# Ten weight loads issued from ScalarE's queue instead of SyncE's, in a cross-attention, attention and expert block

## What was changed

The ten loads leave SyncE's program and are issued in ScalarE's, at steps 1 and 5 of pairs 5 to 7 and at step 1 of pairs 10 to 13, each ahead of what ScalarE does in that step. At step 1 that is the rounding of the third quarter of the pair before, at step 5 the rounding of the pair's first quarter. The loads themselves, and the semaphores that they raise, stay as they were.

```diff
-            def w_qkv_part(c, n):
-                cols = slice(n * D, (n + 1) * D)
-                sp.dma_start(w_qkv_s[:, c, cols], w_qkv[c * P:(c + 1) * P, cols]).then_inc(attn_w_in, 16)
-
-            def gu_part(e, c):
-                sp.dma_start(gu_a[:, e, c], gu_v[:, e, c]).then_inc(gu_in[e], 16)
...
             for a in range(PAIRS):
-                if a == G - 3:
-                    sp.wait_ge(wprime_pe, G)
-                if a == G + 2:
-
-                    sp.wait_ge(q_split_ready, G)
                 for q in range(4):
-                    if G - 3 <= a < G and q % 2 == 0:
-                        w_qkv_part(q // 2, a - G + 3)
-                    if G + 2 <= a < G + 6 and q == 0:
-                        gu_part((a - G - 2) // 2, a % 2)
                     for piece in range(2):
                         turn(a, q, piece)
...
                 for i in range(8):
                     at = 8 * m + i
+                    load_beside(m, i)
...
+            def load_beside(m, i):
+
+                if G - 3 <= m < G and i in (1, 5):
+                    if m == G - 3:
+                        act.wait_ge(wprime_pe, G)
+                    c, cols = i // 4, slice((m - G + 3) * D, (m - G + 4) * D)
+                    act.dma_start(w_qkv_s[:, c, cols], w_qkv[c * P:(c + 1) * P, cols]).then_inc(attn_w_in, 16)
+                if G + 2 <= m < G + 6 and i == 1:
+
+                    e, c = (m - G - 2) // 2, m % 2
+                    act.wait_ge(q_split_ready, G)
+                    act.dma_start(gu_a[:, e, c], gate_up[e, c * P:(c + 1) * P]).then_inc(gu_in[e], 16)
```

## What the kernel has to compute

```python
x = x + xattn(layernorm(x), ctx, mask, Wq, Wk, Wv, Wo)   # 16 heads, 8 kv heads of 128, 2048 keys in each row
x = x + attn(layernorm(x), w_qkv, w_out, q_gain)         # 16 heads of 16, causal, rotated and normed q, k
x = x + ffn(layernorm(x), router, gate_up, down)         # 8 experts, 2 chosen, width 256

def xattn(h, c):
    q, k, v = h @ Wq, c @ Wk, c @ Wv
    return softmax(q @ k.T / sqrt(128)) @ v @ Wo
def attn(x):
    q, k, v = split(x @ w_qkv)
    q, k = rope(unit(q)), rope(unit(k))                  # on every second head
    return softmax(causal(q @ k.T * gain)) @ v @ w_out
def ffn(h):
    gate, up = h @ gate_up[e] + bias                     # for each expert e
    y = (clip(up) + 1) * gate * sigmoid(1.702 * gate)
    return sum(score[e] * (y @ down[e] + bias))
```

## Where the time went without the edit

| what | before |
|---|---|
| time, median of 3 runs (lowest to highest) | 309.2 us (308.32 to 310.17) |
| profiled execution: its own time / its span | 310.22 us / 308.5 us |
| busy: TensorE matmul, VectorE, ScalarE, GpSimd | 94%, 75%, 71%, 59% of the span |
| chain that ended last: TensorE, VectorE, ScalarE, GpSimd, DMA, SyncE's queue | 61%, 10%, 10%, 6%, 5%, 1% |
| DMA queue q1 (SyncE's), share of 16 engines | 80.6% |
| one transpose: time in SyncE's queue; issue to landing | 1.29 us; 3.3 us (medians) |
| one w_qkv part / one gate_up part: issue to landing | 2.8 us / 3.2 us (medians) |
| ScalarE idle until VectorE's maximum, 85 to 128 us / 155 to 212 us | 5.0 us in 5 waits / 7.3 us in 4 waits |
| TensorE's multiplication with the context, waiting for a transpose, whole run | 4.1 us in 3 waits |

### Its profile

How to read it: one execution, slowest core, us unless ns; L and a number is a source line. 1 busy time by engine, 2 the same in 40 slices (tenths; PEclk the granted TensorE clock), 3 DMA queues, 4 the chain that set the end, 5 groups by cost and what they waited for, 6 DMA issues and landing times.

```text
span 308.5 us, 6008 instructions
## 1 busy us (share of the span) xinstructions
PE 288.8 (94%) x1938; PEld 219.9 (71%) x1938; DVE 231.0 (75%) x718; ACT 220.3 (71%) x415; POOL 180.9 (59%) x192
## 2 busy tenths in 40 slices
PE   7899999999999998979989979898999987899996
PEld 7587767777877775657656747575779866778894
DVE  4456997778899987757696796896587448886676
ACT  1716799987979899796887859799886225755642
POOL 3642677877889998595997869566775113000000
PEclk9999999999999999999999999999999999999999
DMA  6999869989999999999999997976999991000000
GB/s 220 404 419 341 155 124 149 180 164 141 170 152 180 191 171 194 174 197 189 174 205 170 210 185 140 195 134 116 167 168 186 273 380 59 2 2 2 0 17 18
DMA packets 144175, 51.84 MB, mean 168 GB/s; under 512 B 136584, under 2 KB 140176, under 8 KB 143376
## 3 DMA queue, kind: packets, MB, share of 16 engines
q1 hardware_dynamic: 143856, 51.20, 80.6%
q10 hardware_dynamic: 288, 0.26, 0.3%
HBM read 17.63 MB, written 0.26 MB: 58 GB/s over the span
## 4 chain that ended last, share of the span: by engine, by line
PE 61%; DVE 10%; ACT 10%; issue 6%; POOL 6%; DMA 5%; SPq 1%; DVEq 0%; ACTq 0%; POOLq 0%
PE ps L1190 7%; PE ps L1162 7%; PE ps L871 6%; PE ps L1192 6%; PE ps L1191 6%; PE ps L1164 6%; PE ps L1163 6%; POOL p L1043 4%; DVE scores L1474 3%; PE ps L1115 3%; PE ps L891 3%; DMA pT<-p 2%; DMA ctxT_s<-in_ctx_turned_dram 2%; ACT p L1273 2%; ACT scores L1266 2%
## 5 line engine op out<-in xcount | busy, mean ns | idle before, releaser
L1043 POOL TENSOR_TENSOR p<-scores,p 128x512 f16<-128x512 f32 x128 | 149.6, 1193 | 50.2 <-ACT p L1273 49.6
L1474 DVE CUSTOM_DVE_ANT_0 scores<-ps,mask_bias,row_max 128x512 f32<-128x512 f32 x96 | 71.8, 748 | 32.2 <-PE ps L1164 31.2
L1190 PE MATMUL ps<-pT,ctx_hi 128*128 128x256 f16 x256 | 70.2, 274 | 4.1 <-DMA pT<-p 4.1
L1192 PE MATMUL ps<-pT,ctx_lo 128*128 128x256 f16 x256 | 69.8, 273 | 0.0
L1191 PE MATMUL ps<-pT,ctx_hi 128*128 128x256 f16 x256 | 69.8, 273 | 0.0
L1273 ACT ACTIVATE p<-scores 128x1024 f16<-128x1024 f32 x64 | 67.7, 1057 | 1.8
L1162 PE MATMUL ps<-ctxT_hi,qs_hi 128*128 128x512 f32 (+1 forms) x128 | 56.7, 443 | 4.6 <-DVE row_max L1474 3.3
L1266 ACT ACTIVATE scores<-scores,neg_max,q_scale 128x1024 f32<-128x1024 f32 x32 | 39.6, 1238 | 16.3 <-DVE neg_max L1481 16.1
L1164 PE MATMUL ps<-ctxT_hi,qs_lo 128*128 128x512 f32 (+1 forms) x128 | 49.6, 387 | 0.0
L1163 PE MATMUL ps<-ctxT_lo,qs_hi 128*128 128x512 f32 (+1 forms) x128 | 49.4, 386 | 0.0
L1190 PEld LDWEIGHTS ps<-pT,ctx_hi 128*128 128x128 f16 x256 | 25.1, 98 | 25.8 <-issue 16.5
(11 more groups left out here) (188 smaller groups left out, 510.6 us busy)
## 6 DMA issues: line engine op xcount, KB each, us to landing
wq_s<-in_L_xattn_Wq_dram SPq DMA_DIRECT2D x4, 512.0 KB, 9.5
ctxT_s<-in_ctx_turned_dram SPq DMA_DIRECT2D x2, 1024.0 KB, 10.7
ctx_s<-in_ctx_dram SPq DMA_DIRECT2D x2, 1024.0 KB, 12.7
wo_s<-in_L_xattn_Wo_dram SPq DMA_DIRECT2D x2, 1024.0 KB, 15.4
pT<-p SPq DMA_TRANSPOSE x128, 3.3
gu_b<-_L_ffn_gate_up_proj_dram SPq DMA_DIRECT2D x4, 512.0 KB, 7.6
down_b__123<-in_L_ffn_down_proj_dram SPq DMA_DIRECT2D x6, 256.0 KB, 8.6
gu_a<-_L_ffn_gate_up_proj_dram SPq DMA_DIRECT2D x4, 256.0 KB, 3.1
```

The lines of the kernel that those rows point to most:

```text
L1043: last = pool.tensor_tensor(p16[:, q, 1, keys], scores[:, q // 2, q % 2 * QUARTER:(q % 2 + 1) * QUARTER][:, keys], p16[:, q, 0, keys], ALU ...
L1190: pe.matmul(u_bank, ch, hi, start=(kb == 0), stop=False)
L1192: mm = pe.matmul(u_bank, cl, hi, start=False, stop=(kb == KB - 1))
L1474: dve.tensor_tensor_reduce(scores[:, h, keys], bank(i % 2), mask_bias[:, b, keys], 1.0, row_max[:, par, i - 1:i] if i % 4 else -MASKED[b], ...
```

## Measured

Run time stayed within half a per cent, down by 0.48%.

The change makes the kernel slightly faster: 307.99 us (306.51 to 309.38, median of 16 runs) against 309.36 us before (308.32 to 311.67, 16 runs). The ratio is 0.9952, with a 95% interval of 0.9931 to 0.9973, so about 0.5%.

A forecast was written before the change was run, and what follows sets the result against it. It took no single engine to set the end in pairs 5 to 13, with a chain mostly through TensorE. Its terms, -0.6 us plus 0 to 1.2 us, summed to around nothing: 309.2 us, range 306.8 to 312.0 us.

The forecast's parts named there:

- What leaves SyncE's queue, about 6.1 us: SyncE's queue: ten load issues removed, six of 0.578 us and four of 0.647 us, together about 6.1 us.
- Most of it is already free: SyncE's queue, 90 to 215 us: loads issued ahead of its waits, 31.0 us in 34, cost the transposes nothing.
- The chain passes through one of the ten, 0.58 us: Load at 128.99 us in SyncE's queue: the only one of ten on the chain, all the old placement visibly costs, 0.58 us.
- ScalarE's new cost, 0 to 1.2 us: ScalarE's queue: ten added issues, estimated 3.5 to 6.1 us, mostly falling into slack; 0 to 1.2 us enters the sum.
- the upper end: ScalarE: two new loads directly ahead of chain roundings at 123.40 and 191.45 us, each costing up to 0.6 us.
- No term for contention: DMA engines: bytes and engines stay the same, so contention gets no term.
- The sum, -0.6 to +0.6 us: Whole kernel: -0.6 us from SyncE's queue plus 0 to 1.2 us on ScalarE, around nothing.

## Afterwards

### Why the prediction was wrong

The prediction said no change, 309.2 us. The kernel became about 0.5% faster, 307.99 against 309.36 us. That lies inside the forecast range, but the ratio of 0.9952 (0.9931 to 0.9973) excludes no change.

The main cause: in pairs 6 and 7 SyncE's queue had no time to spare (no gap over 0.13 us between 98.7 and 178 us), and the w_qkv issues in it delayed the transposes that TensorE needed next. Eight transposes take 11.2 us of the queue per pair, and TensorE needs 11.15 us for its work in a pair; two issues of 0.58 us, 0.62 us each with their gaps, made the queue's share 12.4 us. TensorE then idled for 1.33 and 1.55 us at two waits for transposes, and both are gone in the changed kernel. With the six w_qkv loads alone moved the kernel took 307.64 us, with the four gate_up loads alone 309.87 us; the kernel before, run beside them, took 309.69 us. With the loads on ScalarE but six loads of 1 KB put into SyncE's queue at the old places it took 309.49 us. With no load there, only waits that pass at once and take about half of a load's time, it took 309.73 us; the kernel before, run beside it, took 309.63 us. What matters is the time in the queue, not the bytes and not which ring they use.

- **What leaves SyncE's queue, about 6.1 us: right.** Six issues of 0.578 us and four of 0.647 us (medians).
- **"Most of it is already free", from 31.0 us in 34 waits of the queue: this is the step that failed.** It took the view of the queue's waits, from 90 to 215 us, for idle time. By the records the queue stood idle for 10.5 us in ten gaps, of which only 1.0 us lies ahead of 178 us, none of it in pairs 6 and 7. From 118 to 122 us that view names a wait of 1.2 us, while the timeline has transposes end to end from 116.75 to 122.12 us. With ten issues fewer in the queue the pooled waits went from 31.0 to 35.0 us. For the gate_up loads the conclusion held, since those pairs last 13.5 to 15.8 us and the queue needs 11.2 us; for the w_qkv loads, in pairs of 10.8 to 12.9 us, it didn't.
- **"The chain passes through one of the ten, 0.58 us": too small.** The chain named one load at 128.99 us, and from there left the queue for GpSimd, whose work it gives as what the transpose ahead of the load waited for. That transpose's piece had been ready since 123.03 us, 3.85 us before it was issued, so the way back leads through the queue, where each load ahead had also pushed the same transposes back. Of the six issues' 3.7 us in the queue (six times 0.62 us), 2.9 us reached TensorE in the traces. With pair 7's two loads alone moved, the second wait fell from 1.55 to 0.34 us while the first stayed, and the kernel took 309.13 us.
- **ScalarE's new cost, 0 to 1.2 us: its lower end.** Each issue took 0.33 to 0.40 us of ScalarE's queue. The one at 109.64 us ran beside the copy and the exponential, and the exponential started 0.36 us after the copy's start, against 0.35 us before. The reading under the upper end was wrong too: the roundings on the chain at 123.40 and 191.45 us do not stand behind new loads, the last of which are issued at 115.3 and 184.9 us in the kernel after.
- **No term for contention: held, as far as the landings tell.** The median w_qkv part landed after 2.5 us instead of 2.8 us, a gate_up part after 3.4 instead of 3.1 us (the four alone), and a transpose after 3.4 instead of 3.3 us.
- **The sum, -0.6 to +0.6 us: measured -1.4 us in the medians.** The traces show 2.9 us in the two waits. Both profiled executions are about 1 us off their medians, in opposite directions, so the medians set the size.

The Trainium skill, page "Trainium Kernel Development and Optimization", section "Key Constraints", says of DMAs from several engines that issuing them concurrently "only saves the sequencer's issue time". The runs agree: an issue of 1 KB cost SyncE's queue 0.577 us and one of 128 KB 0.578 us, and either lost the gain. The Trainium skill, page "Perfetto Trace Analysis", section "DMA Instruction — HWDGE (DVE, Sync)", says that the profiled time of such an instruction leaves out the data's movement. The equal 0.577 and 0.578 us bear that out.

It stays open why the gain in the medians (1.4 us) is half of that in the two traces. Some transposes hold the queue for 1.7 to 2.8 us, where most take 1.23 to 1.36 us: 9 of 128 in the trace before and 6 after, at places that differ. One of 2.07 us at 126.88 us lies ahead of the second wait before, and the changed kernel has none between 112 and 145 us. It can be a part of that wait only: with the w_qkv loads alone moved, one of 2.32 us stands at 124.42 us, and TensorE waited 0.26 us near 131 us. What makes them long no run shows. It is also open whether the queue's own pace, 1.40 us for each transpose, is set by the issue alone or by the DMA engines behind it; no run changed that.

### What to carry to other kernels

Judge the slack of a DMA queue by its timeline: add up the issue times of one period and set them against the period of the engine that it feeds. A list of waits summed over many periods, or a chain, can name work that ended while the queue was full: look whether the piece that it names is the one that the instruction needed. Where the queue is about as long as the period, a load among transposes cost its issue time here, with 1 KB as with 128 KB, and it cost nothing in the queue of an engine with long instructions, where its issue passed beside them.

### What the runs showed of the hardware that was not expected

- The same 128 KB load took 0.578 us of SyncE's queue, between transposes, and 0.353 us of ScalarE's (medians). The 15 loads in SyncE's queue after the last transposes took 0.37 to 1.06 us each. No run tells what makes the difference.
- The time of an issue was the same for two sizes: 0.577 us for 128 rows of 8 bytes, 0.578 us for 128 rows of 1 KB (medians).
- A queue filled to 11.2 us of an 11.15 us period is so sharply balanced that some 0.3 us at six places (a gap of 0.41 us where 0.04 to 0.1 us is usual) was enough to bring 1.2 us of TensorE's waits back.
